# Attention and stream mixing over 16 batches: the y product of four batches moved into the tail

### Which function is being tuned?

```python
x_streams = x.reshape(B, T, n, C)                  # n = 4 streams of C = 512
x_pre = jnp.einsum('btnc,btn->btc', x_streams, H_pre)
y = x_pre @ W_branch                               # 512 x 512
x_mixed = jnp.einsum('btij,btjc->btic', H_res, x_streams)   # H_res from 50 Sinkhorn rounds
y_distributed = jnp.einsum('btc,btn->btnc', y, H_post)
return (x_mixed + y_distributed).reshape(B, T, nC)
```

### What does the change do?

The keys of batches 11 to 14 no longer make y of batches 10 to 13. They store the transposed x_pre (pre_t, 256 KB a tile) to a DRAM buffer `pre_rows` instead of y. When the last rows have been returned, the eight tiles are loaded into x_tr, which is free by then. At eight places in the tail, behind Sinkhorn steps 1, 3, 16, 20, 36, 40, 56 and 60, the four matmuls of a tile's y are made, copied to a half of a stage buffer, and stored to `streams`. The loads of mix tiles wait for these stores as they did for the earlier ones. The copy to pre_t now waits for the store of the tile before.

```diff
+    LATE = range(FIRST[-2], FIRST[-2] + GROUPS[-2])
...
     put_loads(TAIL)
     left = known - mixed
+    late_at = {at: (b, ct) for k, b in enumerate(LATE) for ct, at in enumerate(((1, 3), (16, 20), (36, 40), (56, 60))[k])}
+    put(TAIL, "late loads", LATE[0])
     for n in range(SINK):
+        if n in late_at:
+            put(TAIL, "late y", *late_at[n])
         for _ in range((n + 1) * left // SINK - n * left // SINK):
             put_mix(TAIL)
...
+                    elif task[0] == "y" and task[3] == 5 and task[1] in LATE:
+                        b, ct = task[1:3]
+                        w.wait_ge(s_tba, SCALAR_READS["pre", b, ct])
+                        nc.sync.dma_start(pre_rows[b * C + ct * P:b * C + (ct + 1) * P], pre_t[:]).then_inc(s_prest[ct], 16)
+                    elif task[0] == "late loads":
+                        w.wait_ge(s_ret, NB * PAIRS)
+                        for ct in range(CT):
+                            w.wait_ge(s_prest[ct], len(LATE) * 16)
+                        for b in LATE:
+                            for ct in range(CT):
+                                nc.sync.dma_start(late_t(b, ct), pre_rows[b * C + ct * P:b * C + (ct + 1) * P]).then_inc(
+                                    s_late[late_n(b, ct)], 16)
+                    elif task[0] == "late y" or task[0] == "y" and task[3] == 5 and task[1] < OWN_FIRST:
                         b, ct = task[1:3]
                         w.wait_ge(s_tba, SCALAR_READS["y", b, ct])
-                        nc.sync.dma_start(streams[b * C + ct * P:b * C + (ct + 1) * P, STREAMS, :], y_sb[ct][:]).then_inc(
+                        nc.sync.dma_start(streams[b * C + ct * P:b * C + (ct + 1) * P, STREAMS, :], y_of(b, ct)).then_inc(
                             s_yst[ct], 16)
...
-                    elif task[0] == "y" and task[3] == 5:
+                    elif task[0] == "late y" or task[0] == "y" and task[3] == 5 and task[1] not in LATE:
                         b, ct = task[1:3]
                         bank = take_tb("y", b, ct)
                         w.wait_ge(s_small[9], 16)
-                        w.wait_ge(s_tba, SCALAR_READS["pre", b, ct])
+                        if b in LATE:
+                            w.wait_ge(s_late[late_n(b, ct)], 16)
+                            source = late_t(b, ct)
+                        else:
+                            w.wait_ge(s_tba, SCALAR_READS["pre", b, ct])
+                            source = pre_t[:]
                         for k in range(KT):
-                            t = nc.tensor.matmul(bank[:], pre_t[:, k * P:(k + 1) * P], wb[:, k, :], start=k == 0,
+                            t = nc.tensor.matmul(bank[:], source[:, k * P:(k + 1) * P], wb[:, k, :], start=k == 0,
                                                  stop=k == KT - 1)
...
             def pre_out(b, ct):
                 n = TB["pre", b, ct]
                 w.wait_ge(s_tb, n + 1)
+                for i in range(CT):
+                    w.wait_ge(s_prest[i], min(max(b - LATE[0] + (i < ct), 0), len(LATE)) * 16)
                 nc.scalar.copy(pre_t[:], tb[n % 2][:]).then_inc(s_tba, 1)
```

More of the change, by code:

```diff
@@ L34, in wait_ge, with xattn_ffn @@
             self.engine.wait_ge(sem, value)
-def xattn_ffn(nc, x, ctx, ctx_t, x_t, wq_t, wk_t, wv_t, wo_t, bo, g, w_maps_t, base, gate, w_branch, streams, coef_rows, bias_rows, out):
+def xattn_ffn(nc, x, ctx, ctx_t, x_t, wq_t, wk_t, wv_t, wo_t, bo, g, w_maps_t, base, gate, w_branch, streams, coef_rows, bias_rows,
+              pre_rows, out):
     NB, C, N = x.shape
@@ L263, in xattn_ffn @@
         s_yst = [sem(f"s_yst{i}") for i in range(CT)]
+        s_prest = [sem(f"s_prest{i}") for i in range(CT)]
+        s_late = [sem(f"s_late{i}") for i in range(len(LATE) * CT)]
         s_out = [sem(f"s_out{i}") for i in range(2)]
@@ L424, in y_of, with late_n, late_t @@
         def y_of(b, ct):
-            return y_sb[ct][:] if b + 1 < NB else stage[ct][:, 0, :]
+            return stage[ct][:, 0, :] if b + 1 == NB else stage[ct][:, 1, :] if b in LATE else y_sb[ct][:]
+        def late_n(b, ct):
+            return (b - LATE[0]) * CT + ct
+        def late_t(b, ct):
+            n = late_n(b, ct)
+            return x_tr[:, 2 * n:2 * n + 2, :].rearrange("p a c -> p (a c)")
         def kl_count(b, dt, i):
@@ L517, in behind @@
                         load_ctx(task[1], task[2])
-                    elif task[0] == "y" and task[3] == 5 and task[1] < OWN_FIRST:
+                    elif task[0] == "y" and task[3] == 5 and task[1] in LATE:
[11 more added lines that the diff above has]
+                    elif task[0] == "late y" or task[0] == "y" and task[3] == 5 and task[1] < OWN_FIRST:
                         b, ct = task[1:3]
                         w.wait_ge(s_tba, SCALAR_READS["y", b, ct])
-                        nc.sync.dma_start(streams[b * C + ct * P:b * C + (ct + 1) * P, STREAMS, :], y_sb[ct][:]).then_inc(
+                        nc.sync.dma_start(streams[b * C + ct * P:b * C + (ct + 1) * P, STREAMS, :], y_of(b, ct)).then_inc(
                             s_yst[ct], 16)
@@ L1328, in y_out @@
                 if b:
-                    w.wait_ge(s_yst[ct], min(b, OWN_FIRST) * 16)
+                    w.wait_ge(s_yst[ct], (b if b <= LATE[-1] else LATE[0]) * 16)
                 nc.scalar.copy(y_of(b, ct), tb[n % 2][:]).then_inc(s_tba, 1)
@@ L1664 @@
     for name, dims in (("streams", (tokens, STREAMS + 1, cols)), ("coef_rows", (tokens, STREAMS + 1, STREAMS)),
-                       ("bias_rows", (tokens, STREAMS))):
+                       ("bias_rows", (tokens, STREAMS)), ("pre_rows", (tokens, cols))):
         aps.append(nc.dram_tensor(name, dims, F32, kind="Internal").ap())
```

### What did one profiled run look like?

How to read it: one execution, slowest core, us unless ns; L and a number is a source line. 1 busy time by engine, 2 the same in 40 slices (tenths; PEclk the granted TensorE clock), 3 DMA queues, 4 the chain that set the end, 5 groups by cost and what they waited for, 6 DMA issues and landing times.

```text
span 2560.8 us, 35404 instructions
## 1 busy us (share of the span) xinstructions
PE 2421.1 (95%) x12042; PEld 1919.9 (75%) x12042; DVE 1729.0 (68%) x4111; ACT 1180.8 (46%) x2491; POOL 1092.7 (43%) x1107
## 2 busy tenths in 40 slices
PE   7999999999999999999999999999999999899876
PEld 6888878887878778787877778777778877777522
DVE  4454567676767557776776567667687757986687
ACT  4444444445354454545444454544445344453334
POOL 1535536172635427263543616245272532622510
PEclk9999999999999999999999999999999999999889
DMA  7113221313123432312213253343302333231175
GB/s 237 55 62 99 74 96 56 107 40 103 63 71 96 127 119 83 114 62 71 95 67 99 80 153 93 121 141 98 126 34 85 98 114 109 69 96 35 33 222 170
DMA packets 193375, 247.79 MB, mean 97 GB/s; under 512 B 40620, under 2 KB 106924, under 8 KB 193196
## 3 DMA queue, kind: packets, MB, share of 16 engines
q1 hardware_dynamic: 193196, 245.53, 30.4%
HBM read 174.88 MB, written 70.60 MB: 96 GB/s over the span
## 4 chain that ended last, share of the span: by engine, by line
PE 58%; DVE 19%; POOL 10%; issue 8%; ACT 3%; SPq 1%; DMA 1%; POOLq 0%; DVEq 0%; ACTq 0%
PE kc_bank L663 15%; PE big L722 7%; PE tb L764 4%; PE big L637 3%; PE tb L649 3%; PE big L639 3%; PE big L638 3%; PE tb L775 3%; POOL x_tr L1566 3%; DVE stats L919 3%; PE big L696 2%; PE big L698 2%; PE big L697 2%; POOL q_sb L1546 2%; PE tb L707 2%
## 5 line engine op out<-in xcount | busy, mean ns | idle before, releaser
L1270 ACT COPY turned<-tb 128x512 f32<-128x512 f32 x512 | 298.4, 586 | 751.0 <-PE tb L707 480.2
L722 PE MATMUL big<-merged,turned 128*128 128x256 f32 x2048 | 491.8, 383 | 30.6 <-ACT turned L1270 20.5
L663 PE MATMUL kc_bank<-ctxt,turned 128*128 128x256 f32 x2048 | 480.3, 381 | 3.0 <-DMA ctxt<-in_ctx_t 3.0
L722 PEld LDWEIGHTS big<-merged,turned 128*128 128x128 f32 x2048 | 384.4, 190 | 102.1 <-DVE on L1010 15.5
L663 PEld LDWEIGHTS kc_bank<-ctxt,turned 128*128 128x128 f32 x2048 | 375.0, 191 | 55.1 <-issue 9.1
L1521 POOL TENSOR_TENSOR in_l<-x_sb,in_h 128x512 fp32r<-128x512 f32 x128 | 167.5, 1336 | 581.8 <-ACT in_h L1310 581.5
L1546 POOL TENSOR_TENSOR q_sb<-q_sb,qsum 128x1024 f32<-128x1024 f32 x128 | 243.5, 1903 | 272.3 <-DVE qsum L1001 272.3
L1010 DVE SCALAR_TENSOR_TENSOR on<-big,nrm,g_rows 128x256 f32<-128x256 f32 x256 | 111.9, 479 | 221.4 <-POOL nrm L1559 221.1
L637 PE MATMUL big<-in_h,wk_h 128*128 128x512 f32 x512 | 238.5, 466 | 15.6 <-DVE in_l L851 10.1
L696 PE MATMUL big<-wq_h,in_h 128*128 128x512 f32 x512 | 236.3, 462 | 13.0 <-DVE q_sb L989 12.5
L979 DVE TENSOR_REDUCE qmax<-big 128x8 f32<-128x512 f32 x256 | 176.3, 689 | 96.1 <-PE big L698 91.6
(11 more groups left out here) (156 smaller groups left out, 4388.5 us busy)
## 6 DMA issues: line engine op xcount, KB each, us to landing
mix_ld<-streams SPq DMA_DIRECT2D x147, 240.0 KB
ctxt<-in_ctx_t SPq DMA_DIRECT2D x64, 512.0 KB, 4.1
x_sb<-in_x SPq DMA_DIRECT2D x64, 512.0 KB, 6.2
x_tr<-in_x_t SPq DMA_DIRECT2D x64, 512.0 KB, 6.7
stage<-in_ctx SPq DMA_DIRECT2D x60, 512.0 KB, 4.1
streams<-x_sb SPq DMA_DIRECT2D x56, 512.0 KB, 3.1
out<-mix_out SPq DMA_DIRECT2D x147, 192.0 KB, 2.2
streams<-y_sb SPq DMA_DIRECT2D x28, 256.0 KB, 2.1
```

The source lines that it names most:

```text
L663: t = nc.tensor.matmul(kc_bank[:, 0:C], turned[n % 3][:, j * P:(j + 1) * P], ctxt[:, nt, :], start=nt == 0, stop=nt == NT - 1)
L722: t = nc.tensor.matmul(big[2 + p % 2][:, half], turned[n % 3][:, dt * P:(dt + 1) * P], merged[:, dt, :], start=dt == 0, stop=dt == DT - 1)
L1270: nc.scalar.copy(turned[k % 3][:], tb[n % 2][:]).then_inc(s_tba, 1)
```

### How fast was the old version?

| what | value |
| --- | --- |
| time, median of 3 runs | 2563.99 us (2558.45 to 2567.48) |
| profiled execution, its own time | 2562.54 us |
| its span | 2560.8 us |
| TensorE busy | 2421.1 us, 95% |
| VectorE, ScalarE, GpSimd busy | 68%, 46%, 43% |
| chain that ended last, share of TensorE | 58% |
| the same, share of the y matmuls (L764) | 4% |
| y of batch 15 in the chain of the tail | 3.70 us from 2453.45, 3.44 us from 2475.51 |
| last mix tile of batches 6 to 9 (64 rows of output) | its matmul at 2438.76 us |
| last return of a pair (misc L744) | begins at 2416.89 us |
| last copy of a mix tile in the chain | 2521.74 us |
| DMA over the span | 97 GB/s mean |

### Faster or slower?

Run time stayed within half a per cent, down by 0.32%.

The changed kernel took 2555.06 us in the median of seven runs (2552.45 to 2558.88), the kernel before 2563.61 us (2558.45 to 2567.48, seven runs): a ratio of 0.9968, 95% interval [0.9959, 0.9977], 8.6 us less. It is faster, by a third of a per cent. The forecast was 2560 us with a range of 2545 to 2576.

A forecast was written before the change was run, and what follows sets the result against it. TensorE was taken to set the pace up to about 2410 us, then a tail stream waiting for loads and stores. Keys -21 us plus tail +17 us gave -4 us, so 2560 us, range 2545 to 2576.

The forecast's parts named there:

- The gain in the keys: Keys, up to about 2410 us: eight y tiles of four 592 ns matmuls leave TensorE's path, giving back 19 to 22 us.
- 3.70 and 3.44 us a tile, not 2.4: Tail: the y tiles of batch 15 stand in its chain at 3.70 and 3.44 us each, not 2.4.
- The cost in the tail: Tail, 2421 to 2522 us: the eight late y tiles add 17 us, 7 for two and 10 for six.
- a stream that waits for its loads and stores: Tail: some 53 mix tiles, one every 1.9 us, wait for loads and for stores of two output buffers.
- the first two tiles: Start of the late tiles, clock 0.73: about 3.5 to 4.5 us each, mostly exposed, 7 us.
- The other six: Remaining late y tiles in the tail: 1.5 to 2 us each, store traffic included, 10 us.
- the 28: Tail: TensorE idles 7 us in 25, about 28 us in all, which y could use, but not freely.
- The traffic: Tail: each late tile's price includes 1.2 us of store traffic at 220 GB/s; pre_t stores in the keys stay off the path.
- The reload of 2 MB: Reload of the stored tiles: mostly falls into the stretch with DMA at 0.30; no separate cost in the sum.
- way to a slower kernel: Tail already full: each late tile costs its whole 3.5 us plus 1.2 us stores, 37 against 20 saved, ending at 2581 us.
- way to a faster one: Tail: TensorE's idle time swallows most y tiles, 12 to 18 us remain, ending at 2548 us.
- three cases: Whole kernel: faster by over 0.3%, chance 0.38; within 0.3%, 0.35; slower by over 0.3%, 0.27.

### Why was the prediction right, and where its sizes were off?

**The main cause of the outcome.** The four batches' y took eight tiles of TensorE's time out of the keys, where it is busy 96% and every y tile lies on the chain, and put them into the tail, where TensorE works through its tasks in a fixed order and had few idle moments that they could use. In one trace of each kernel the tail began 26.8 us earlier and grew by 19.7 us (102.4 to 122.1, from its first Sinkhorn step to its last mix copy); what is left is 7.1 us in the traces and 8.6 in the medians, 2563.61 to 2555.06 us. In the part of the tail where the late tiles stand, TensorE's busy time grew by 25.6 us and its idle time fell from 14.6 to 9.1 us. That idle time used is most of the profit. Running only a quarter of each late tile took 13.8 us off the tail again, with all transfers kept; leaving out the reload took 1.2 us, and leaving out the stores nothing. So TensorE's time is shown as the cause of 13.8 of the 19.7 us; the other 5.9 are divided only in part, and the turns in the banks and the copies of y on ScalarE were never taken out alone.

**The gain in the keys, forecast 19 to 22 us: right in kind, too small, 26.8 measured.** The prediction counted a tile as four matmuls of 592 ns, 2.37 us, and so 18.9 us in all. The source line has four matmuls, but its row counts 256 records for 32 tiles, eight a tile, each of which overlaps the next. From the chain of the kernel before:

```profile
1963.51 3.43 PE tb L764 x8
1984.49 3.44 PE tb L764 x8
```

A tile holds TensorE for 3.44 us, eight tiles for 27.5. With a quarter of these tiles' matmuls left where they were in the keys, the old kernel ran 20.1 us faster, against 20.6 by 3.44 us a tile. The prediction had seen that the chain gave y some 4% of the span where its own count gave 3%, and let the count stand. 32 x 3.44 us are 110 us, 4.3% of the span. The Trainium skill, "FP8 and Floating Point Precision", section "TensorE Precision Notes", says that a true fp32 matmul takes four passes through the array. The Trainium skill, "TensorE: Matmul & The Clock Gate", section "Wait — 56ns, not 53.3ns?", gives 215.7 ns from start to start for 512 columns at the full clock. An estimate from the two pages is 4 x 4 x 215.7 ns = 3.45 us a tile, and the trace agrees with its 3.44.

**"3.70 and 3.44 us a tile, not 2.4" in the tail.** The prediction read these two tiles of batch 15 from the chain of the tail and took the difference for a surcharge of the tail, for it kept 2.4 us in the keys. The 3.44 us are the plain price of a tile, the same as in the keys; only the 0.26 us that the other has on top belong to the tail.

**The cost in the tail, forecast 17 us: 19.7 measured.** The prediction let a y tile hold back the next mix tile, because banks, copies and matmuls go in one order. The quartered tiles show this for TensorE's time; what the banks and the copies add was not separated. It took the old tail for a stream that waits for its loads and stores. But for its first 24 us the chain of the old tail ran through the Sinkhorn steps on VectorE and ScalarE, without one matmul, and in the changed kernel y matmuls stand in it from the start: their part of the tail's chain went from 7.2 us to 34.2. Sizes: the first two tiles were put at 3.5 to 4.5 us each because of the low clock; they took 6.53 us (granted clock 0.55) and 3.68 us. After both, the second mix tile was 5.5 us behind its place in the old tail, so 7 us was somewhat high. The other six were put at 1.5 to 2 us each, 10 us together, and cost 14.2, or 2.4 each: that is the term that was mis-sized. Part of the reason is that they last 3.6 us or more instead of 2.4, and two of them 4.91 and 4.50 us at a granted clock of 0.73 and 0.80; in all the eight tiles lasted 34.1 us from first record to last, where eight of the 3.60 us seen at the full clock are 28.8. Part is that the last 43 us of the tail, with 16.7 us of idle TensorE, lie behind the last late tile and can't serve them. The idle time ahead of that was 14.6 us, not the 28 that the prediction counted over the whole tail. One thing worked the other way: with TensorE busier the granted clock of that part rose from 0.85 to 0.91, and its mix matmuls were busy 32.3 us instead of 36.0.

**The traffic: priced too high in its share.** The prediction included 1.2 us of store traffic for each late tile. Without these stores in the tail (the y rows were written in the keys instead), and with SyncE no longer waiting for the copies of y, the tail took 122.3 us, the same. That the stores of pre_t in the keys cost nothing fits the runs: the keys gave back 26.8 us, nearly the whole 3.44 us a tile. The reload of 2 MB, which the prediction put into a quiet stretch at no price, made TensorE wait 2.75 us for the first tile; without the reload the tail was 1.2 us and the kernel by medians 3.3 us shorter, so that was nearly right.

**The two other ways, and the sum.** The prediction's way to a slower kernel, that the tail is so full that each tile costs its whole time and its traffic, 37 us against 20, did not happen: late tiles that held TensorE for 27.5 us or more cost 19.7. Its way to a faster one, that idle time swallows most tiles and 12 to 18 us remain, did not happen either: 8.6 remained. The net forecast of -4 us held in sign, and in a range of 31 us, but in size it was less than half of the 8.6 measured. That it came so near is in part luck: both terms were too small, the gain by about 6 us and the cost by about 3, and the two errors cancelled in part. Of its three cases it gave the one that came, faster by over 0.3%, a chance of 0.38; the measured 0.32% has an interval of 0.23 to 0.41%.

### What carries over to other kernels?

Before multiplying a mean duration by the number of instructions in the source, divide the row's count by the number of tiles (here 256 records for 32 tiles, eight and not four), and take the time of a tile from the chain or the timeline: records that overlap are longer than the distance between their starts (here 592 ns against 430). Work moved from a full engine into a stretch where the same engine is 70% busy pays mainly for the idle time that lies among the places where it stands: here that fell by 5.6 us of 14.6, while the 16.7 us of idle time behind the last of them stayed. When a stream's loads are issued behind its own matmuls, a long wait for DMA doesn't show that DMA is the limit: take away the transfers and the matmuls in separate runs.

### What did the runs show of the hardware that was not expected?

Taking 2.1 MB of stores out of a stretch with a DMA share of 0.72 (206 GB/s) left its length unchanged (122.3 us against 122.1), and the same stretch ran at 233 GB/s once TensorE had less to do.

One execution of the kernel with quartered late tiles took 13323.2 us, where four others of it took 2539.4 to 2544.24 us. Its page of the profile:

```profile
PE 13281.1 (100%) x11994; PEld 8917.0 (67%) x11994; DVE 1696.7 (13%) x4111; ACT 1187.2 (9%) x2491; POOL 1082.4 (8%) x1107
```

Only TensorE was slow, some 5.5 times (13281 us busy against 2404 in another trace of the same kernel), from the first 200 us to the end; the other engines' busy times are within 2% of that trace's (VectorE 1697 against 1730 us, ScalarE 1187 against 1181), and the line of granted clocks is missing from this page. What caused it stays open.
